# Expert units of a pair and a whole batch, with shared tiles by 64-row products, and three up turns inside attention's last value groups

### What is the reference?

```python
x = x + y @ wo.T
flat = _rmsnorm(x, ln2_w).reshape(-1, Cx)
probs = jax.nn.softmax(flat @ router_w.T, axis=-1)
tp, ti = jax.lax.top_k(probs, TOPK)
tp = tp / (jnp.sum(tp, axis=-1, keepdims=True) + 1e-09)
weights = jnp.sum(tp[..., None] * jax.nn.one_hot(ti, NE, dtype=flat.dtype), axis=1)
out = jnp.zeros_like(flat)
for e in range(NE):
    hh = jax.nn.silu(flat @ w1[e].T) * (flat @ w3[e].T)
    out = out + weights[:, e:e + 1] * (hh @ w2[e].T)
return x + out.reshape(Bx, Tx, Cx)
```

### What was edited?

A unit is now a pair of experts and a whole batch, in two halves of 512 tokens: six up turns, then eight down products. The weights are laid out anew: tile 0 holds 128 hidden rows of the even expert, tile 2 holds 128 of the odd one, and tile 1 holds the 42 that are left of each, on the upper and the lower 64 rows. So four down products have full height and four have 64 rows, each of the latter in another quadrant of the array. The two experts' outputs go to two banks, with the halves of the tokens on opposite partitions; the gates are laid out to match (64 transfers of 128 KB where 32 had 256 KB). Gate and value have three banks each (two before), and twelve hidden tiles where there were six. The sums have two sides, brought together by products with the identity and a swap of halves, once per batch. The last batch's last pair isn't added by GpSimd but by these products. The first three up turns are issued among the last value groups of attention, and side work has new places.

```diff
+DUOS = BATCH * EPAIRS
+DTURNS = 2 * HTILES
+TURNS = DUOS * DTURNS
+EARLY_UPS = (6, 2, 1)
+LAG = DTURNS + 2
...
-        moe_when = {"den0": (2, 3, 4), "wo0": (6, 6, 7), "wo1": (8, 8, 9), "var0": (11, 12, 13), "var1": (11, 12, 14),
-                    "route0": (16, 16, 17), "pick0": (18, 18, 19), "pick1": (20, 20, 21), "pick2": (22, 22, 23),
-                    "pick3": (24, 24, 25), "pick4": (26, 26, 27), "back0": (29, 30, 30)}
+        moe_when = {"den0": (7, 7, 7), "wo0": (11, 11, 10), "wo1": (11, 11, 11), "sq0": (13, 13, 13), "sq1": (13, 13, 13),
+                    "var0": (17, 17, 25), "var1": (17, 17, 25), "dev0": (18, 19, 16), "dev1": (18, 19, 17),
+                    "route0": (29, 29, 29), "pick0": (31, 31, 31), "pick1": (31, 31, 31), "pick2": (31, 31, 31),
+                    "pick3": (37, 37, 37), "pick4": (37, 37, 37), "back0": (42, 42, 42)}
...
+                    for c in range(2):
+                        to = (c + e) % 2
+                        sp.dma_start(gates[CHAN * to:CHAN * (to + 1), b % 2, e, :],
+                                     w_dram[e:e + 1, TOK * b + HALF * c:TOK * b + HALF * (c + 1)].broadcast_to([CHAN, HALF])
+                                     ).then_inc(gates_in[b][e // 2], 16)
...
-            output_half(len(HALVES) - 1)
...
+            for n in range(TURNS):
+                if n == 3:
+                    output_half(len(HALVES) - 1)
                 act.wait_ge(h1_ready, n + 1)
                 if n >= 4:
                     act.wait_ge(hid_ready, n - 3)
-                act.activation(silu1[:, n % 4, :], ps[:, n % 2, :], ACT.Silu).then_inc(silu_ready, 1)
+                act.activation(silu1[:, n % 4, :], ps[:, n % 3, :], ACT.Silu).then_inc(silu_ready, 1)
...
-                dve.tensor_tensor(gated_y[:, m % 2, :], ps[:, 4 + m % 2, :],
-                                  gates[:, b % 2, q, HALF * (k % 2):HALF * (k % 2 + 1)], ALU.mult).then_inc(gy_ready, 1)
+                for side in range(2):
+                    dve.tensor_tensor(gated_y[u % 2][:, side, :], ps[:, 6 + side, :], gates[:, b % 2, 2 * q + side, :],
+                                      ALU.mult).then_inc(gy_ready, 1)
...
+            def up(n):
+                if n < TURNS:
+                    if n % (EPAIRS * DTURNS) == 0:
+                        pe.wait_ge(tok_in[n // (EPAIRS * DTURNS)], 64)
+                    if n >= 3:
+                        pe.wait_ge(silu_ready, n - 2)
+                if n >= 4:
+                    pe.wait_ge(hid_ready, n - 3)
...
+            for at, (kind, n) in enumerate(pe_work):
+                if len(pe_work) - at in EARLY_UPS:
+                    begin(EARLY_UPS.index(len(pe_work) - at))
...
-                pe.wait_ge(hid_ready, 3 * m + 3)
-                if m >= 2:
-                    pe.wait_ge(gy_ready, m - 1)
-                for i, odd in ((0, 0), (1, 1), (1, 0), (2, 1)):
-                    rows = slice(CHAN, P) if odd else slice(0, CHAN)
-                    mm = pe.matmul(ps[rows, 4 + m % 2, :], w2[:, m % EPAIRS, i + odd, :], hid[:, (3 * m + i) % 6, :],
-                                   start=i == odd, stop=i == odd + 1)
+                q = u % EPAIRS
+                pe.wait_ge(hid_ready, DTURNS * (u + 1))
+                y_free(u)
+                low, high = gate_rows, value_rows
+                tiles = [[hid[(DTURNS * u + HTILES * c + i) % len(hid)] for i in range(HTILES)] for c in range(2)]
+                for c, (even, odd) in enumerate(((low, high), (high, low))):
+                    pe.matmul(ps[even, 6, :], w2[:, q, 0, :], tiles[c][0], start=True, stop=False)
+                    pe.matmul(ps[odd, 7, :], w2[:, q, 1, :], tiles[c][2], start=True, stop=False)
+                for c, (even, odd) in enumerate(((low, high), (high, low))):
+                    pe.matmul(ps[even, 6, :], w2[low, q, 2, :], tiles[c][1][low], start=False, stop=True)
+                    mm = pe.matmul(ps[odd, 7, :], w2[high, q, 2, :], tiles[c][1][high], start=False, stop=True)
                 mm.then_inc(y2_ready, 1)
...
+            for n in range(TURNS + LAG - DTURNS + 1):
+                if len(EARLY_UPS) <= n <= TURNS:
+                    up(n)
+                if n >= LAG and (n - LAG) % DTURNS == 0:
+                    downs((n - LAG) // DTURNS)
+                if n > EPAIRS * DTURNS and n % (EPAIRS * DTURNS) == LAG + 3:
+                    finish(n // (EPAIRS * DTURNS) - 1)
+                for i in moe_at[0].get(n, []):
+                    side(i)
...
-            t[:, e // 2, HID * (e % 2):HID * (e % 2 + 1)] = w[e].T
+            t[:, q, 2 * odd] = w[e, :P].T
+            t[:, q, 1, CHAN * odd:CHAN * odd + REST] = w[e, P:].T
```

More of the change, by code:

```diff
@@ L44 @@
 REST = HID - P
-CHUNKS = BATCH * 2
+DUOS = BATCH * EPAIRS
[3 more added lines that the diff above has]
+LAG = DTURNS + 2
 NEG = -1e30
@@ L54 @@
           ("center", 128), ("chan_mean", 128), ("bn_mean", 128), ("den_sel", 128), ("ident", 128),
-          ("ident2", 64), ("expert_id", 8), ("eps5", 1), ("eps6", 1), ("eps56", 1)]
+          ("swap", 128), ("expert_id", 8), ("eps5", 1), ("eps6", 1), ("eps56", 1)]
 def param_columns():
@@ L204, in vit_tower @@
         PT = early[:, 4 * TOK:12 * TOK].rearrange("p (i h t) -> p i h t", i=4, h=HEADS)
-        gates = early[:, 4 * TOK:12 * TOK].rearrange("p (i q t) -> p i q t", i=2, q=EPAIRS)
+        gates = early[:, 4 * TOK:12 * TOK].rearrange("p (i e t) -> p i e t", i=2, e=EXPERTS)
         w2 = early[:, 12 * TOK:13 * TOK].rearrange("p (q s o) -> p q s o", q=EPAIRS, s=4)
@@ L234, in vit_tower @@
         silu1 = early[:, 2 * TOK:4 * TOK].rearrange("p (i t) -> p i t", i=4)
[L235 to L238, removed]
+        gated_y = [tile(8 - i).rearrange("p (s t) -> p s t", s=2) for i in range(2)]
+        acc = [tile(i).rearrange("p (s t) -> p s t", s=2) for i in range(2)]
+        final = tile(10).rearrange("p (i t) -> p i t", i=2)
+        last_rows = final[:, (BATCH - 1) % 2].rearrange("p (c k o) -> p c k o", c=2, k=4)
         kt_flat = KT[:].rearrange("p i t -> p (i t)")
@@ L241, in vit_tower @@
         w_high, w_low = kt_flat[:, 0:NW], kparts[:, 0:NW]
+        hid = ([cut(tile(4 + i // 2), i % 2) for i in range(6)]
+               + [cut(t, i) for t in (normed[:, 0, :], mix[:, 0, :], high[:, 0, :].bitcast(F32)) for i in range(2)])
         toks_high = [QT[:, b, 0, :] for b in range(BATCH)]
@@ L288, in vit_tower @@
         fin_ready = sem("fin_ready"); fin_out = sem("fin_out")
+        last_ready = sem("last_ready"); last_out = sem("last_out")
+        stored_last = [sem(f"stored_last{i}") for i in range(2)]
         stored = [sem(f"stored{i}") for i in range(2)]
@@ L326, in vit_tower, with last_downs @@
                 moe_at[e].setdefault(n, []).append(i)
[L328 to L337, removed]
+        side_bank = [None if name in ("pick", "den", "sq", "dev") else 7 if name in ("route", "back") else 6 + c for name, _, c in side_order]
+        def last_downs(n):
+            return (n - LAG) // DTURNS
+        sides_between = {}
+        for n, items in moe_at[0].items():
+            sides_between.setdefault(last_downs(n) + 1, []).extend(i for i in items if side_bank[i])
         def tokens(n, half, q):
@@ L459, in _ @@
                 gates_of(b, range(EXPERTS))
+            sp.wait_ge(last_out, 1)
+            for c in range(2):
+                sp.dma_start(out[BATCH - 1].rearrange("(c k s) o -> s c k o", c=2, k=4)[:, c, 2:4],
+                             last_rows[:, c, 2:4, :]).then_inc(stored_last[1], 16)
+            sp.wait_ge(stored_last[1], 32)
         @block.gpsimd
@@ L549, in _, with add_up @@
             over_denominators(LATE)
[L551 to L562, removed]
-                    if q == 1:
[L564 to L568, removed]
+            def add_up(b, q):
+                step = 8 * b
+                for side in range(2):
+                    u = EPAIRS * b + q
+                    pool.wait_ge(gy_ready, 2 * u + side + 1)
+                    to = acc[b % 2][:, side, :]
+                    if q == 1:
+                        if b >= 2:
+                            pool.wait_ge(fin_ready, b - 1)
+                        pool.wait_ge(acc_step, step + side)
+                        pool.tensor_tensor(to, gated_y[(u - 1) % 2][:, side, :], gated_y[u % 2][:, side, :], ALU.add).then_inc(acc_step, 1)
+                    else:
+                        pool.wait_ge(acc_step, step + 2 * q + side)
+                        pool.tensor_tensor(to, to, gated_y[u % 2][:, side, :], ALU.add).then_inc(acc_step, 1)
@@ new lines, in add_base @@
+            def add_base(b):
+                rows = slice(CHAN * (b % 2), CHAN * (b % 2 + 1))
+                pool.wait_ge(base_ready, 2 * (b // 2) + 2)
+                for side in range(2):
+                    pool.wait_ge(acc_step, 8 * b + 2 + side)
+                    to = acc[b % 2][rows, side, :]
```

(212 more changed lines are left out.)

36 lines of the change are left out of this document (4 added, 32 removed).

### Where does the old version spend its time?

One profiled execution on the slowest core, in us unless ns is written; L12 is line 12 of the kernel. 1 busy time (PEld: TensorE's weight loads), 2 busy tenths in 40 slices (PEclk: granted clock), 3 DMA queues, 4 the chain that ended last, 5 costly groups with the idle time before them and its releaser, 6 DMA issues.

```text
span 468.4 us, 7049 instructions
## 1 busy us (share of the span) xinstructions
PE 397.0 (85%) x2670; PEld 198.3 (42%) x2670; DVE 273.1 (58%) x458; ACT 217.2 (46%) x335; POOL 125.5 (27%) x106
## 2 busy tenths in 40 slices
PE   2999967358788699999999877878989999999994
PEld 2764422013265444544353433335444444444442
DVE  0021666823888579997986652734785555655551
ACT  1024734226530435967779877451533343333430
POOL 1009910000340112122432542215223132231422
PEclk9999988767985579999999999985999999999998
DMA  8950000200068600000000085903505217000000
GB/s 291 424 190 1 1 0 0 91 1 1 0 162 199 158 1 15 11 6 11 14 2 13 15 192 132 231 15 76 116 0 129 69 34 170 1 13 1 11 13 11
DMA packets 12972, 33.04 MB, mean 71 GB/s; under 512 B 6588, under 2 KB 6844, under 8 KB 12428
## 3 DMA queue, kind: packets, MB, share of 16 engines
q1 hardware_dynamic: 8572, 30.63, 23.8%
q10 hardware_dynamic: 4368, 1.97, 1.5%
HBM read 21.32 MB, written 1.18 MB: 48 GB/s over the span
## 4 chain that ended last, share of the span: by engine, by line
PE 58%; DVE 17%; ACT 10%; SPq 5%; issue 5%; DMA 3%; POOL 1%; POOLq 0%; DVEq 0%; ACTq 0%
PE ps L1395 12%; PE ps L1425 12%; PE ps L1134 7%; PE ps L1302 6%; PE ps L1337 5%; PE ps L1128 5%; DVE work L1097 4%; PE ps L1321 4%; SPq L350 3%; DVE small L978 2%; PE ps L1437 2%; ACT early L766 2%; PE ps L1296 2%; DMA work<-in_tok_W 2%; PE ps L1109 2%
## 5 line engine op out<-in xcount | busy, mean ns | idle before, releaser
L978 DVE TENSOR_REDUCE small<-ps 128x1 f32<-128x512 f32 (+3 forms) x160 | 91.8, 630 | 22.4 <-PE ps L1302 21.5
L800 ACT ACTIVATE early<-ps 128x512 f32<-128x512 f32 x96 | 56.5, 598 | 99.7 <-PE ps L1395 94.3
L1097 DVE TENSOR_TENSOR work<-early,ps 128x512 f32<-128x512 f32 x96 | 65.7, 687 | 53.5 <-PE ps L1395 24.4
L1395 PE MATMUL ps<-QT,KT 64*128 64x512 f32 x384 | 80.6, 431 | 15.4 <-DVE work L1097 8.6
L766 ACT ACTIVATE early<-ps 128x1024 f32<-128x1024 f32 (+3 forms) x96 | 74.5, 809 | 40.2 <-PE ps L1321 38.6
L1425 PE MATMUL ps<-work,early 128*64 128x512 f32 x256 | 63.7, 619 | 0.8 <-DVE work L1097 0.8
L562 POOL TENSOR_TENSOR work<-work 128x512 f32<-128x512 f32 x24 | 30.7, 1280 | 122.5 <-DVE work L1085 122.5
L1302 PE MATMUL ps<-KT,QT 64*128 64x512 f32 (+3 forms) x192 | 63.0, 463 | 0.3
L1395 PEld LDWEIGHTS ps<-QT,KT 64*128 64x128 f32 x384 | 39.1, 188 | 54.3 <-ACT early L800 30.3
L1134 PE MATMUL ps<-work,params 128*128 128x512 f32 (+2 forms) x104 | 47.8, 662 | 16.6 <-DVE work L871 9.9
L1321 PE MATMUL ps<-QT,KT 64*128 64x512 f32 (+3 forms) x192 | 49.0, 411 | 7.1 <-DMA QT<-placing 5.2
(11 more groups left out here) (132 smaller groups left out, 399.5 us busy)
## 6 DMA issues: line engine op xcount, KB each, us to landing
early<-routing_weights SPq DMA_DIRECT2D x32, 256.0 KB, 6.2
early<-in_x SPq DMA_DIRECT2D x2, 2304.0 KB, 17.3
early<-in_x SPq DMA_DIRECT2D x2, 2048.0 KB, 12.3
QT<-high SPq DMA_DIRECT2D x16, 128.0 KB, 2.7
QT<-high SPq DMA_DIRECT2D x8, 256.0 KB, 4.7
QT<-low SPq DMA_DIRECT2D x8, 256.0 KB, 5.0
KT<-kparts SPq DMA_DIRECT2D x12, 128.0 KB, 2.7
work<-in_rope SPq DMA_DIRECT2D x2, 512.0 KB, 4.9
```

The source lines that it names most:

```text
L800: act.activation(silu1[:, n % 4, :], ps[:, n % 2, :], ACT.Silu).then_inc(silu_ready, 1)
L978: dve.tensor_reduce(dst, src, AX.X, ALU.max).then_inc(maxed, 1)
L1097: dve.tensor_tensor(hid[:, n % 6, :], silu1[:, n % 4, :], ps[:, 2 + n % 2, :], ALU.mult).then_inc(hid_ready, 1)
L1395: return pe.matmul(ps[:, bank, :], w[rows, q, i, :], cut(t[k // 2], k % 2)[rows], start=term == 0, stop=term == 2)
```

### How fast was the old version?

| | before |
|---|---|
| median of 3 runs | 471.46 us (471.1 to 477.52) |
| profiled execution, its time | 470.48 us |
| its span | 468.4 us |
| granted TensorE clock, mean | 0.911 |
| TensorE products, busy | 397.0 us, 2670 |
| VectorE busy | 273.1 us, 458 |
| ScalarE busy | 217.2 us, 335 |
| GpSimd busy | 125.5 us, 106 |

### Did it help?

The edit saved 8.2% of the run time.

The changed kernel takes 433.5 us (median of 4 runs, 432.67 to 437.66) where the kernel before takes 471.75 us (4 runs); the ratio is 0.918, with a 95% interval of 0.909 to 0.928. The profiled execution has a span of 432.6 us (468.4 before), 375.0 us of it with TensorE products (397.0 before), and a mean granted clock of 0.909 (0.911 before).

The account below looks back on a forecast made before the run. TensorE's order of products was taken to bound the expert stage: 16 times 2.1 us is 33 us, plus 8 us beside it, so 471 - 41 gives 430 us; 445 us if only the overlap fails, 475 us at worst.

Parts of the forecast that it names:

- The pair's sum: Expert stage, steady state: six turns, down products and 0.4 us more take 7.3 us per two old units instead of 9.4.
- waits of 0.4 us: Up turns: TensorE stood about 0.4 us before an old unit's third turn for VectorE's hidden tile; the third banks should remove it.
- The split between the causes: Steady-state gain per pair: small products 0.9 us, not 1.9; the 0.4 us wait removed; scalings give back perhaps 0.3 us.
- the overlap: Down products: 64-row products on four quadrants run at the same time; if only this fails, 15 us come back: 445 us.
- The step on VectorE: Expert stage: two scalings in a row on VectorE give back perhaps 0.3 us a pair.
- The 8 us beside the steady state: Units up to about 327 us: slack of one more turn, side work moved and three early turns bring 8 us more.
- the 2.71 us wait: Early expert stage, kernel before: one table switch on ScalarE was said to have held TensorE for 2.71 us.
- Finish and end: Finishing, four times with twice the products, was counted as even, and so was the end.
- The forecast's worst case: Expert stage: late side work and routing weights of the second pair stall tens of us, 64-row products don't overlap: 475 us.

### Why was the prediction right, and which of its steps were not?

The main cause: TensorE's order of products bounds the expert stage, and each pair of experts on a batch now costs it 7.34 us where it cost 9.38. That is 16 times 2.04, 33 us of the 40 us by which the end came closer to the last score product of attention. The third bank for gate and value is the larger part: with two banks each put back (and one early turn less), that stretch grew by 18.6 us, and a pair by 1.20 us. The 64-row products on four quadrants are the smaller: with full-height products put back it grew by 11.3 us, and a pair by 0.67 us. With both undone, and no early turns, it grew by 28.6 us, about the sum.

- **The pair's sum held, in part by luck: 7.3 us forecast, 7.34 measured.** Its terms were off in both directions. Six turns took 4.45 us, not 6 x 0.69 = 4.1; the 64-row products took 1.02, not 0.9; and in place of waits of 0.4 us almost none was left.
- **The split between the causes was off.** The forecast gave the quadrants about 1.0 us a pair; they gave 0.69, since 64-row products took 1.02 us, and full-height ones in their place 1.71. It gave the removed wait 0.8 us, less 0.3 to 0.4 handed back; the third bank gave 1.20. These named gains make 1.4 to 1.5 us of the 2.1 us forecast for a pair. The rest came in unnamed: the forecast's terms make 3 x 0.69 + 1.9 + 0.4 = 4.4 us of an old unit that took 4.69, and the sum for the new one leaves the other 0.3 us out. Had only the overlap failed, the forecast wanted 15 us back; with full-height products put back the stretch took 11.3 us more, and the median 7.9.
- **The step on VectorE was much too large.** Two scalings in a row were to hold TensorE for about 0.3 us a pair. From 352 to 425 us the profile shows 0.8 us of waiting in all, ahead of the last down products. What the scalings still cost is about 0.05 us a pair: the fourth turn of a unit starts 0.16 us behind VectorE's first hidden tile after them (365.50 behind 365.34 us), and the products next to it come about that much late. Most of the 0.3 us by which six turns exceed 6 x 0.69 lies at changes of shape: up products follow each other by 0.23 us inside the turns, by 0.33 just behind the down products, and the next down products come 0.32 behind the last of them.
- **The 8 us beside the steady state held as a sum; one of its causes didn't.** With the stage's units at their steady price and its finishes taken out, 21.3 us remained before (178.7 - 32 x 4.69 - 7 x 1.04) and 13.7 us after (136.5 us from the fourth turn to the last down product, plus 2.1 us for three early turns, less 16 x 7.34, less finishes of 7.5), 7.6 us less. That forecast leaned on three causes: one more turn of slack, new places for the side work, and the early turns. The early turns have no part that can be measured: without them the median was 434.4 us against 433.5. Nor was the 2.71 us wait one table switch: ScalarE loaded tables twice (1.28 us each) and did other work between. What the traces show is fewer waits for ScalarE (2.5 us in place of 6.6) and no long stretch at half clock: before, 13.7 us at a granted clock of 0.53 followed TensorE's wait of 2.71 us; after, 3.5 us at 0.54 followed one of 1.85 us. With the quadrants, the third banks and the early turns all undone, the kernel still ended 11.7 us closer to the last score product than before, of which 2.2 us are the steady state; its waits for ScalarE were 2.9 us. That the new places of the side work are the cause of the rest is argued from the waits; no run moved them alone, and with one trace of each kernel it is open how often the clock falls for that long.
- **Finish and end came out even, as forecast**: finishes inside the stage took 7.3 us before and 7.5 after, and it was 6.9 us from the last down product to the end in both. Of the 7.5 us, 3.5 are the one finish at half clock; the other two took 1.98 each.
- **The forecast's worst case did not come**: the second pair's routing weights, sent later, held nothing up; no wait of TensorE in the second half of the stage goes back to them.
- **The 3.5 us from the forecast to the median.** The 40.3 us from the last score product on are what was forecast (41), but in the changed kernel's trace the score products ended 4.5 us later than before, in code that is the same. The traces fall into two kinds there, whatever was changed: the last score product starts at 261.3 to 261.6 us (the kernel before; full-height products put back; all three parts undone) or at 265.8 to 267.3 (the changed kernel; two banks put back; no early turns). Where the executions without a trace fall is not known.

A product of another shape behind the one before cost 0.15 us: in the down products the first record of each shape stands 0.57 us ahead of the next pair, later ones 0.42, and with full-height products in both places the second four paid nothing (0.42 from the first on). The Trainium skill says in "TensorEngine Tiling (Array Packing)", section Tiling Modes, that a change of tiling mode drains the engine, while a change of tile alone doesn't. The trace agrees: products in four quadrants in turn start 0.01 us or less apart.

### What carries over to other kernels?

Where one engine's order of products bounds a stage, read the period from start to start and split it into products and waits; then size each gain by the step that it removes. A wait of a few tenths of a us that recurs each unit can be worth more than a pass of products saved: here one more bank each for gate and value removed 1.20 us a pair of experts on a batch, four quadrants 0.69. Work moved ahead of a stage need not be a gain: without the three early turns the median was 0.9 us higher, within the spread of the runs.

### What did the runs show of the hardware beyond expectation?

Going over to down products of another shape cost TensorE 0.15 us each time (0.57 us to the next pair, then 0.42); twice in each of 16 units, this is nearly 5 us. And stretches that no edit touched differed by 4 to 6 us between traces: from 60 to 80 us the granted clock was 0.83 in those whose last score product came early, and 0.59 to 0.67 in the others. What tips it stays open. And the same wait need not bring the same fall: the changed kernel ran its first finish at 0.54 behind a wait of 1.85 us, and without the early turns the same finish kept 1.00 behind one of 1.9 us.
